# Keeping every fourth step of the adjacency transposed in HBM between the two layers, with the group norm on GpSimd

### What is the reference?

```python
h = jnp.maximum(_layernorm(x), 0.0)
msg = h @ W + B
sens = jnp.exp(-(1.0 / adj - 1.0) ** 2 / 0.5)
x = x + jnp.where(adj < 1.0, sens, 0.0) @ msg               # layer 1, adj is 8192 x 8192 f32
h = jnp.maximum(_layernorm(x), 0.0)
h = jax.nn.relu(adj @ h @ gcn_w + gcn_b)                    # layer 2
h = (h - mean(h)) * lax.rsqrt(var(h) + EPS) * ln_g + ln_b
x = x + mamba(h)                                            # scan over the 8192 rows, 256 channels, 16 states
```

### Which lines change?

In all groups but the first, steps 2, 6, 10 and 14 ("raw" steps) are handled in another way.

- Layer 1: TensorE transposes the raw step unmasked, half of it into a third PSUM slot. VectorE copies the two halves to an SBUF tile, a DMA keeps this tile in HBM (1 MB a step, 60 steps), and VectorE masks from this tile into the edge buffer. ScalarE's Ln reads the masked step from SBUF in one instruction.
- Layer 2: the raw step is loaded from HBM already transposed and multiplied from its slot. Its 16 transposes and ScalarE's four copies are left out.
- VectorE masks one or two steps ahead, and copies the group's sum at step 7 instead of step 8.
- Mean, variance, Newton steps and the norm of each group run on GpSimd; VectorE keeps the sum with x and bn_stats. ScalarE's two small activations for the root stay at step 11, and `add_x` moves from step 10 to step 11.

```diff
@@ -53,6 +53,26 @@
 QUAD = 4
 BANK = 512
 LN_EXP = "natural_log_exp_and_others"
+KEEP = 4
+KEPT = 2
+RAWS = K // KEEP
+def raw(g, k):
+    return k % KEEP == KEPT and not (isinstance(g, int) and g == 0)
+def raw_no(g, k):
+    return RAWS * (g - 1) + (k + KEEP - 1 - KEPT) // KEEP
+def plain_no(g, k):
+    if isinstance(g, int) and g == 0:
+        return k
+    return K + (K - RAWS) * (g - 1) + k - (k + KEEP - 1 - KEPT) // KEEP
 def after(eng, sem, count):
...
@@ -91,6 +111,33 @@
 VARIANCE = 7
+def pool_variance_steps(nc, stats, mean, var, diff):
+    return [
+        lambda: nc.gpsimd.tensor_tensor(mean, stats[:, :, 1], stats[:, :, 4], ALU.add),
+        lambda: nc.gpsimd.tensor_tensor(diff, stats[:, :, 1], stats[:, :, 4], ALU.subtract),
+        lambda: nc.gpsimd.tensor_tensor(var, stats[:, :, 2], stats[:, :, 5], ALU.add),
+        lambda: nc.gpsimd.tensor_scalar(mean, mean, 0.5, None, ALU.mult),
+        lambda: nc.gpsimd.tensor_scalar(diff, diff, 0.5, None, ALU.mult),
+        lambda: nc.gpsimd.tensor_tensor(diff, diff, diff, ALU.mult),
+        lambda: nc.gpsimd.tensor_scalar(var, var, 1.0 / D, EPS, ALU.mult, ALU.add),
+        lambda: nc.gpsimd.tensor_tensor(var, var, diff, ALU.add),
+    ]
+POOL_VARIANCE = 8
+def pool_newton_steps(nc, root, var, work):
+    return [
+        lambda: nc.gpsimd.tensor_tensor(work, root, root, ALU.mult),
+        lambda: nc.gpsimd.tensor_tensor(work, work, var, ALU.mult),
+        lambda: nc.gpsimd.tensor_scalar(work, work, -0.5, 1.5, ALU.mult, ALU.add),
+        lambda: nc.gpsimd.tensor_tensor(root, root, work, ALU.mult),
+    ]
 def newton_steps(nc, root, var, work):
     return [
...
@@ -117,6 +164,7 @@
     msg = sb("msg", [P, N // P, D])
     edge = sb("edge", [P, EDGES, JB * GR])
+    stage = sb("stage", [P, 2, JB * GR])
     w0_sb = sb("w0_sb", [D, D])
     b0_bc = sb("b0_bc", [P, 2 * RB, D])
     yt = sb("yt", [D, GR])
...
-    turn_ps = ps[:, 0:4 * BANK].rearrange("p (s c) -> p s c", s=2)
+    turn_ps = [ps[:, 0:2 * BANK], ps[:, 2 * BANK:4 * BANK], ps[:, 6 * BANK:8 * BANK]]
     acc = ps[:, 4 * BANK:5 * BANK]
     misc = ps[:, 5 * BANK:6 * BANK]
     turned_rows = messages = ps[:, 6 * BANK:8 * BANK]
...
@@ -187,11 +245,18 @@
             sp.wait_ge(x1_kept, 16 * (g + 1))
             sp.dma_start(x_in, x_v[g]).then_inc(xg_here, 16)
+        def keep_raw(g, q):
+            n = RAWS * (g - 1) + q
+            sp.wait_ge(copied, 2 * n + 4)
+            sp.dma_start(rows_turned[g, q], stage[:, q % 2]).then_inc(raw_kept[q % 2], 16)
         def keep_rows(g):
             sp.wait_ge(x1_ready, g + 1)
             sp.dma_start(out_v[g], x1).then_inc(x1_kept, 16)
         sp.sem_inc(x1_kept, 16)
+        for kept in raw_kept:
+            sp.sem_inc(kept, 16)
         for k in range(K):
             load(0, k)
             if k < 4:
...
@@ -206,14 +271,24 @@
                 p["load"](sp)
         sp.wait_ge(msg_ps, K // 2)
-        with sp.Fori(1, G) as g:
+        def group(g):
             for k in range(K):
                 load(g, k)
                 if k == 2:
                     fetch_rows(g - 1)
                 if k == ROWS_AT + 2:
                     keep_rows(g - 1)
+                if k in (KEPT + 5, KEPT + 9, KEPT + 13):
+                    keep_raw(g, (k - KEPT - 5) // KEEP)
+                if k == KEPT + 1 and not (isinstance(g, int) and g == 1):
+                    keep_raw(g - 1, RAWS - 1)
+        group(1)
+        with sp.Fori(2, G) as g:
+            group(g)
         fetch_rows(G - 1)
+        keep_raw(G - 1, RAWS - 1)
     def keep_last_rows(sp):
         sp.wait_ge(x1_ready, G)
...
@@ -239,6 +314,39 @@
             pool.wait_ge(mean_off, j + 1)
             nc.gpsimd.tensor_tensor(v, v, wide(root0), ALU.mult).then_inc(normed, 1)
+        chain = Chain(pool, p_own)
+        def variance(g):
+            o = own * g
+            pool.wait_ge(gstats_ready, g + 1)
+            *most, last = pool_variance_steps(nc, stats, mean[:, :], var[:, :], work[:, :])
+            for n, step in enumerate(most):
+                chain(step(), o + 1 + n)
+            last().then_inc(gvar_ready, 1)
+        def newton(g):
+            o = own * g + POOL_VARIANCE - 1
+            pool.wait_ge(groot_ready, g + 1)
+            pool.wait_ge(gvar_ready, g + 1)
+            for n, step in enumerate(pool_newton_steps(nc, root[:, :], var[:, :], work[:, :])):
+                chain(step(), o + 1 + n)
+        def norm_group(g):
+            o = own * g + POOL_VARIANCE - 1 + NEWTON
+            for r in range(RB):
+                ins = nc.gpsimd.tensor_scalar(rows[:, r, :], x1[:, r, :], mean[:, r:r + 1], root[:, r:r + 1],
+                                              ALU.subtract, ALU.mult)
+            chain(ins, o + 1)
+            nc.gpsimd.tensor_scalar(h2[:, RB * g:RB * (g + 1), :], rows, 0.0, None, ALU.max).then_inc(h2_ready, 1)
+        for g in range(G):
+            variance(g)
+            newton(g)
+            norm_group(g)
+            pool.wait_ge(h2_ready, g + 1)
+            pool.sem_inc(rows_free, 1)
     def group_root(act, g):
         act.wait_ge(gvar_ready, g + 1)
         nc.scalar.activation(root[:, :], var[:, :], ACT.Ln).then_inc(gln_ready, 1)
...
@@ -262,11 +370,16 @@
         def logarithm(g, k):
             c = K * g + k
+            if raw(g, k):
+                act.wait_ge(raw_masked, raw_no(g, k) + 1)
+                e = edge[:, k % EDGES, :]
+                nc.scalar.activation(e, e, ACT.Ln, bias=TINY).then_inc(ln_done, 2)
+                return
             after(act, mm_done, c - EDGES + 1)
             for s in range(2):
                 act.wait_ge(turned, 2 * c + s + 1)
-                nc.scalar.activation(edge[:, k % EDGES, s * 2 * BANK:(s + 1) * 2 * BANK], turn_ps[:, s, :],
+                nc.scalar.activation(edge[:, k % EDGES, s * 2 * BANK:(s + 1) * 2 * BANK], slot_of(g, k, s),
                                      ACT.Ln, bias=TINY).then_inc(ln_done, 1)
         def reciprocal(g, k):
...
@@ -292,8 +405,11 @@
                 rows_root()
         with act.Fori(1, G) as g:
             for k in range(K):
+                if raw(g, k):
+                    weigh(g, k - 2)
                 logarithm(g, k)
-                weigh(g, k - 2)
+                if not raw(g, k):
+                    weigh(g, k - 2)
                 reciprocal(g, k)
                 if k == LAG + 4:
                     group_root(act, g - 1)
...
@@ -337,6 +452,30 @@
             nc.vector.scalar_tensor_tensor(out=a, in0=a, scalar=1.0, in1=a, op0=ALU.is_lt, op1=ALU.mult
                                            ).then_inc(masked, 1)
+        def mask_raw(g, k):
+            c, n = K * g + k, raw_no(g, k)
+            q = k // KEEP
+            dve.wait_ge(raw_kept[q % 2], 16 * (RAWS // 2 * (g - 1) + q // 2 + 1))
+            for s in range(2):
+                dve.wait_ge(turned, 2 * c + s + 1)
+                nc.vector.tensor_copy(stage[:, q % 2, s * 2 * BANK:(s + 1) * 2 * BANK], slot_of(g, k, s)
+                                      ).then_inc(copied, 1)
+            after(dve, mm_done, c - EDGES + 1)
+            dve.wait_ge(copied, 2 * n + 4)
+            a = stage[:, q % 2]
+            nc.vector.scalar_tensor_tensor(out=edge[:, k % EDGES, :], in0=a, scalar=1.0, in1=a, op0=ALU.is_lt,
+                                           op1=ALU.mult).then_inc(raw_masked, 1)
+        def mask_ahead(g, k):
+            ahead = k + 1 if k % KEEP != KEPT - 1 else k + 2
+            if ahead < K:
+                mask(g, ahead)
+            elif not (isinstance(g, int) and g == G - 1):
+                mask(g + 1, 0)
         def exponent(g, k):
             dve.wait_ge(recip_done, K * g + k + 1)
             e = edge[:, k % EDGES, :]
...
@@ -346,6 +485,8 @@
         def take_y(g):
             dve.wait_ge(mm_done, K * (g + 1))
+            dve.wait_ge(rows_free, g + 1)
             nc.vector.tensor_copy(yt[:, :], acc).then_inc(yt_ready, 1)
         def add_x(g):
...
@@ -358,31 +499,7 @@
             dve.wait_ge(x1_ready, g + 1)
             for r in range(RB):
                 ins = nc.vector.bn_stats(stats[:, r, :], x1[:, r, :])
-            chain(ins, base0 + own * g + 1)
-        def variance(g):
-            o = base0 + own * g
-            *most, last = variance_steps(nc, stats, mean[:, :], var[:, :], work[:, :])
-            for n, step in enumerate(most):
-                chain(step(), o + 2 + n)
-            last().then_inc(gvar_ready, 1)
-        def newton(g):
-            o = base0 + own * g + VARIANCE
...
@@ -398,27 +515,29 @@
                 if k == MESSAGES_AT:
                     dve.wait_ge(weights, 32)
                 add_bias(k - MESSAGES_AT)
-        with dve.Fori(1, G) as g:
+        dve.sem_inc(copied, 2)
+        dve.sem_inc(rows_free, 1)
+        mask(1, 0)
+        def group(g):
             for k in range(K):
-                mask(g, k)
-                if k == LAG + 1:
+                exponent(g, k - 2)
+                if k == LAG:
```

(102 more changed lines are left out.)

### What does the profiler show before the change?

How to read it: one execution, slowest core, us unless ns; L and a number is a source line. 1 busy time by engine, 2 the same in 40 slices (tenths; PEclk the granted TensorE clock), 3 DMA queues, 4 the chain that set the end, 5 groups by cost and what they waited for, 6 DMA issues and landing times.

```text
span 3249.3 us, 42552 instructions
## 1 busy us (share of the span) xinstructions
PE 3057.6 (94%) x13504; PEld 1827.7 (56%) x13504; DVE 2776.2 (85%) x2520; ACT 2504.0 (77%) x2956; POOL 796.3 (25%) x600
## 2 busy tenths in 40 slices
PE   4999999999999999999999999999999999999865
PEld 4665555555555655555655555655556555565422
DVE  7988888888888888870169999999999999999987
ACT  5899999999999999993466666667666676666642
POOL 3400000000000000000024444444444444444444
PEclk9999999999999999999999999999999999999978
DMA  7576666666667666665576766667776777667522
GB/s 223 162 207 191 197 197 196 192 199 189 201 195 208 194 197 200 195 179 163 177 247 250 269 254 249 249 241 277 260 248 248 257 267 262 246 242 264 204 90 83
DMA packets 329551, 696.18 MB, mean 214 GB/s; under 512 B 13865, under 2 KB 48178, under 8 KB 313010
## 3 DMA queue, kind: packets, MB, share of 16 engines
q1 hardware_dynamic: 329394, 694.28, 65.2%
HBM read 684.79 MB, written 9.44 MB: 214 GB/s over the span
## 4 chain that ended last, share of the span: by engine, by line
PE 33%; issue 29%; ACT 16%; POOL 12%; DVE 8%; SPq 1%; DMA 1%; ACTq 0%; POOLq 0%; DVEq 0%
PE ps_layer L470 14%; POOL y L783 10%; ACT edge L275 7%; ACT edge L269 7%; PE ps_layer L1123 6%; PE ps_layer L458 6%; PE ps_layer L1109 4%; DVE hs L1057 3%; ACT edge L261 1%; DVE adj_slot L337 1%; PE ps_layer L1158 1%; POOL whole L794 1%; PE ps_layer L1166 1%; DMA adj_slot<-in_adj_dram 1%; SPq L182 0%
## 5 line engine op out<-in xcount | busy, mean ns | idle before, releaser
L470 PE MATMUL ps_layer<-edge,msg 128*128 128x512 f32 x2048 | 939.7, 603 | 34.7 <-DVE yt L349 33.3
L1123 PE MATMUL ps_layer<-whole,h 128*128 128x512 f32 x2048 | 968.7, 596 | 0.0
L946 ACT ACTIVATE whole<-ps_layer 128x512 f32<-128x512 f32 x1024 | 555.9, 594 | 533.9 <-PE ps_layer L1109 533.0
L343 DVE SCALAR_TENSOR_TENSOR edge<-edge 128x2048 f32<-128x2048 f32 x256 | 600.0, 2344 | 156.0 <-ACT edge L275 155.9
L783 POOL TENSOR_TENSOR y<-y,hc 128x1024 f32<-128x1024 f32 x224 | 528.2, 2358 | 780.2 <-DVE hc L1066 779.9
L1057 DVE TENSOR_TENSOR_SCAN hs<-da,state,ps_layer 128x512 f32<-128x512 f32 x512 | 626.1, 1264 | 52.6 <-ACT da L930 44.2
L1109 PEld LDWEIGHTS ps_layer<-ident,adj_slot 128*128 128x128 f32 x4096 | 480.4, 142 | 279.8 <-issue 257.9
L470 PEld LDWEIGHTS ps_layer<-edge,msg 128*128 128x128 f32 x2048 | 376.3, 194 | 420.3 <-issue 418.7
L337 DVE SCALAR_TENSOR_TENSOR adj_slot<-adj_slot 128x2048 f32<-128x2048 f32 x256 | 588.4, 2298 | 17.4 <-DMA adj_slot<-in_adj_dram 16.2
L458 PEld LDWEIGHTS ps_layer<-ident,adj_slot 128*128 128x128 f32 x4096 | 468.0, 143 | 176.0 <-issue 86.3
L1109 PE MATMUL ps_layer<-ident,adj_slot 128*128 128x128 f32 x4096 | 543.9, 277 | 11.3 <-issue 7.6
(11 more groups left out here) (93 smaller groups left out, 1369.4 us busy)
## 6 DMA issues: line engine op xcount, KB each, us to landing
adj_slot<-in_adj_dram SPq DMA_DIRECT2D x512, 1024.0 KB, 5.8
bc_sb<-bc_rows SPq DMA_DIRECT2D x128, 1024.0 KB, 6.4
x_both<-in_x_dram SPq DMA_DIRECT2D x16, 256.0 KB, 6.3
out_dram<-x_both SPq DMA_DIRECT2D x16, 256.0 KB, 6.1
og<-out_dram SPq DMA_DIRECT2D x16, 256.0 KB, 7.0
out_dram<-og SPq DMA_DIRECT2D x16, 256.0 KB, 11.9
bc_rows<-xp SPq DMA_DIRECT2D x16, 64.0 KB, 2.2
b_bc<-in_L_gnn_B_dram SPq DMA_DIRECT2D x1, 512.0 KB, 15.9
```

Of the source, the lines that this page charges most:

```text
L343: nc.vector.scalar_tensor_tensor(out=e, in0=e, scalar=2.0, in1=e, op0=ALU.subtract, op1=ALU.mult).then_inc(expo_done, 1)
L470: ins = nc.tensor.matmul(acc, msg[:, j, :], edge[:, k % EDGES, b * GR:(b + 1) * GR], start=(j == 0), stop=(j == N // P - 1))
L946: nc.scalar.activation(whole[:, k % 2, b, :], bank(b % 2), ACT.Identity).then_inc(kept, 1)
L1123: ins = nc.tensor.matmul(acc, h2[:, j, :], whole[:, k % 2, b, :], start=first, stop=last)
```

### How long did it take before?

| | before |
|---|---|
| time, median of 3 (us) | 3258.68 (3256.77 to 3268.3) |
| profiled execution: time, span (us) | 3251.05, 3249.3 |
| mean granted clock | 0.976 |
| TensorE busy | 3057.6 us, 94% |
| VectorE busy | 2776.2 us, 85% |
| ScalarE busy | 2504.0 us, 77% |
| GpSimd busy | 796.3 us, 25% |
| mean DMA rate | 214 GB/s |

### Did it help?

New time over old: 1.032, so slower.

| | before | changed |
|---|---|---|
| time, median of 4 (us) | 3261.1 (3256.77 to 3268.3) | 3367.39 (3362.2 to 3367.98) |
| profiled execution: time, span (us) | 3251.05, 3249.3 | 3367.52, 3365.7 |
| mean granted clock | 0.976 | 0.949 |
| layer 1: first to last copy of a group's sum (us) | 1302.2 | 1441.8 |
| layer 2: from there to the last copy out of `acc` (us) | 1594.7 | 1567.6 |

The change makes the kernel slower: the ratio is 1.032, with a 95% interval of 1.0298 to 1.0343. The spans differ by 116.4 us. Layer 1 is 139.6 us longer, 9.3 us a group; layer 2 is 27.1 us shorter; what lies ahead of and behind the two adds the last 4 us.

The account below looks back on a forecast made before the run. The prediction took ScalarE to bound layer 1, and TensorE and VectorE to be nearly full in layer 2. A 57 us layer 2 gain against 25 us of losses gave -32 us: 3228 us, range 3190 to 3288 us.

Parts of the forecast that it names:

- 5 us for the roots: Layer 1: 5 us of loss in all for group roots that wait on GpSimd.
- The strongest way to a slower time: Layer 1: eight small GpSimd operations stall ScalarE's root 6 us a group, 90 us; about 3290 us; chance of slower 0.2.
- Layer 1 bound by ScalarE, its work unchanged: Layer 1: ScalarE, busy 993.7 of 1000 us, sets the time and its work stays.
- The earlier sum: Layer 1: takes away TensorE's 25.3 us in 11 groups, beside ScalarE, so gives a few us at most.
- The raw steps' chain, 20 us forecast: Layer 1: exponent, two copies and mask, 6.9 of 7.2 us; stalls of 0.2 to 0.5 us in 60 steps, some 20 us.
- Layer 2, 57 us forecast: Layer 2: gain of 57 us, from 8 us in group 1 and 14 x 3.5 us in later groups.
- the 8: Layer 2, group 1, all TensorE: gains in full about 8 us of left-out transposes from four steps.
- The 3.5 us: Layer 2, groups 2 to 15: gain per group from VectorE's wait for decay rates, 27.9 us in 800.

### Why was the prediction wrong?

**The outcome and its cause.** A gain of about 1% was forecast, 3228 us, and the change cost 3.2%, 3367 us. The main cause is one wait. ScalarE bounds layer 1, and with the change it stands 100.3 us in 15 groups, 6.7 us in each, before the small activation for the group's root, because four of GpSimd's eight variance steps of 128x4 elements take 2.1 to 2.3 us each and the eight take 10.0 us. Each takes 0.2 us when VectorE does nothing beside it. With the root alone put two steps later in ScalarE's order the kernel took 3236 us, 131 us less: the 100 us of this wait, 24 us of waits for the masks of the raw steps that went with it, and 6 us in layer 2. With VectorE held off during the eight steps it took 3290 us, 77 us less, and each step took about 0.2 us.

**The mechanism of the slow steps.** A GpSimd operation that begins while VectorE runs its mask or exponent (both inputs in SBUF, 2.29 us) ends within 0.1 us of that operation's end; beside VectorE's copies out of PSUM it takes 0.2 us. The chain of dependent steps meets a new VectorE operation again and again, so it costs VectorE's operation lengths and not its own. By the Trainium skill, page "SBUF — State Buffer", section "SBUF: two separate sides", VectorE and GpSimd share a pair of SBUF ports, and a VectorE operation with two SBUF inputs that started first holds it to its end against a GpSimd operation that reads SBUF. The traces agree: 2.17 us beside such an operation, 0.20 us with VectorE idle.

**The step that failed: 5 us for the roots.** The sum had 5 us for roots that wait on GpSimd, worked out from no row; it was 100.3 us. The strongest way to a slower time did name this place, and put it at 6 us a group and 90 us in all, close to the 6.7 us and 100.3 us measured. The closeness is luck: it took each of the eight steps for 1.19 us long by itself, 9.5 us together, where the trace has four held for 2.1 us or more and four of 0.2 us, 10.0 us with the gaps. Its 3290 us was also too low by its own terms: 3259 us less 57 for layer 2, plus 20 for the raw steps and 90 for the roots, is 3312 us before any loss in layer 2. What sets the length of such a step was there to read before the change, in layer 2, where the 128x6 operation took 1.18 to 1.20 us in 14 of its 16 places and 0.20 us in the other two:

```profile
2271.35 2.37 POOL L823 TENSOR_TENSOR y<-y,sz 128x1024 f32<-128x1024 f32 x1
2272.38 2.43 DVE L1066 TENSOR_TENSOR hc<-hs,bc_sb 128x1024 f32<-128x1024 f32 x1
2273.68 1.19 POOL L811 TENSOR_TENSOR xc<-xc,one 128x6 f32<-128x6 f32 x1
...
3082.90 1.23 DVE L1046 TENSOR_TENSOR ps_layer<-ps_layer,bc_sb 128x1024 f32<-128x1024 f32 x1
3083.63 0.20 POOL L811 TENSOR_TENSOR xc<-xc,one 128x6 f32<-128x6 f32 x1
```

VectorE's operation, 1.22 us elsewhere, begins in a long GpSimd operation and takes 2.43 us. GpSimd's next one, six elements wide, then ends where VectorE's ends (2274.87 beside 2274.81). In the last two lines the same step begins beside a VectorE operation that has one of its inputs in PSUM, and takes 0.20 us. With that reading, a step that meets one of layer 1's operations would have been priced at up to their 2.29 us, and the 5 us could not have stood. The change had also left little room: the sum with x went from step 10 to step 11, right ahead of the root, and in one group of the changed kernel ScalarE had 3.4 us of work left when the eight steps began (884.86 to 888.24 us). Whether that move alone would have hurt was not tried.

**Layer 1 bound by ScalarE, its work unchanged: right in the main.** The layer grew by 139.6 us, and ScalarE's waits for the root and for the mask of the raw steps are 139.5 us. Its busy time rose too, from 1276.3 to 1284.3 us. In a raw step the first Exp stands directly behind the Ln whose tile it reads, since the Exp of two steps earlier was moved ahead of the Ln; it begins 1.95 us after the Ln begins, where the next activation elsewhere follows after 1.80 us (here with the root two steps later):

```profile
1088.07 1.92 ACT L376 ACTIVATE edge<-edge 128x2048 f32<-128x2048 f32 x1 [0.96 <-DVE edge L468]
1090.02 1.91 ACT L388 ACTIVATE edge<-edge 128x2048 f32<-128x2048 f32 x1
...
1093.65 1.91 ACT L369 ACTIVATE edge<-edge 128x2048 f32<-128x2048 f32 x1
1095.45 1.91 ACT L388 ACTIVATE edge<-edge 128x2048 f32<-128x2048 f32 x1
```

That is some 9 us in 60 raw steps, about what the busy time rose by; that the order is the reason was read from the kernel and not tried. The earlier sum was forecast to take away TensorE's wait for it, and to be worth little. It was worth little, but the wait mostly stayed: 25.7 us in 15 groups, against 33.3 us before. Without raw steps it was gone.

**The raw steps' chain, 20 us forecast: too low for the changed kernel.** ScalarE waits 39.2 us there. Part of it follows from the fault above: with the root two steps later it is 15.3 us, inside what was expected, 0.2 to 0.5 us in each of 60 steps. It grows with what VectorE has to do, to 59.8 us with the norm back on VectorE.

**Layer 2, 57 us forecast: 27 us measured.** Group 1, all TensorE, gave 6.9 us of the 8. Group 2 gave 1.8 us. In groups 3 to 15 the forecast had 3.5 us each and 1.4 us came, 1297.2 against 1315.6 us for the thirteen. The 3.5 us took all of VectorE's 27.9 us idle before the scans for the wait for the decay rates; that wait was 24.6 us of it. VectorE's work in the thirteen groups is the same, 1240.0 against 1241.4 us. Its wait for the decay rates did not vanish: with the root two steps later it is 19.9 us in them, against 39.6 us before, and they are 21.6 us shorter. The transposes were not all that ScalarE stood behind. TensorE also got new waits, in that kernel:

```profile
PE ps_layer L1249 <- DMA adj_slot<-in_adj_dram: 40.6, 13, 3.5
PE ps_layer L1303 <- DVE u L1149: 39.3, 13, 3.8
```

Once a group it waits 3.1 us for a load of adj and once for u, where before the change it waited 29.6 us for u in all and not for a load. Whether the late load holds VectorE back was not tried.

**What the whole is worth.** Kept transposed, the raw steps cost 23.6 us in layer 1 and give 33 us in layer 2, and the norm on GpSimd together with the earlier sum gives 10.5 us in layer 1, as long as ScalarE asks for the root two steps later: 3236 us against 3259 us.

### What carries over to other kernels?

Before a chain of small dependent steps moves to GpSimd, look at what VectorE runs beside it: with operations of 2.29 us that have two SBUF inputs, a step that met one cost up to 2.3 us and not 0.2 us, and a step beside a copy out of PSUM cost 0.2 us. Such a chain may be slow at no cost, if the in-order engine that takes its result asks late enough: two steps later in ScalarE's order was worth 131 us. When the strongest rival's price rests on an operation with two lengths (0.2 and 1.19 us here), find out from the timeline what tells them apart before giving it a chance, and see that the stated range holds the time that this rival gives.

### What else the runs showed

In the changed kernel, behind ScalarE's wait for the root, TensorE stood 7.06 us, and then ran its next transposes at the lower of its two levels, 1.2 GHz (granted clock 0.52 over 896 to 900 us), and the ones after at 2.4 GHz (granted clock 1.00 over 903 to 909 us):

```profile
896.28 3.68 PE L587 MATMUL ps_layer<-ident,adj_slot 128*128 128x128 f32 x16 [7.06 <-ACT edge L382]
...
903.23 1.91 PE L587 MATMUL ps_layer<-ident,adj_slot 128*128 128x128 f32 x16
```

ScalarE has no wait for TensorE in that layer, so it cost no time that shows.

In both kernels without raw steps layer 2 was 26 and 31 us longer than before the change, although layer 2's steps are the same. VectorE stands there before the first scan of every second group, four or five times, 5.2 to 6.6 us each, for nothing that the profile shows; in the kernel before these gaps are 1.1 us:

```profile
2039.07 2.45 DVE L1187 TENSOR_TENSOR_SCAN hs<-da,state,ps_layer 128x512 f32<-128x512 f32 x2 [6.64 <-issue]
```

Every second group is where the loop over layer 2's groups turns. These gaps are 30.0 us in all in the kernel that is 31 us longer and 22.7 us in the other, against 4.4 us before, most of the excess; their cause stays open. So the 33 us that the raw steps give in layer 2 are counted against the kernel before the change; against the kernel without raw steps and with the root two steps later it is 59.5 us, of which some 16 us are these gaps (22.7 against 6.3 us).
